# Whose queue carries the negative maxima into the query stacks: SyncE's or ScalarE's

**Profiler page.** How to read it: one execution, slowest core, us unless ns; L and a number is a source line. 1 busy time by engine, 2 the same in 40 slices (tenths; PEclk the granted TensorE clock), 3 DMA queues, 4 the chain that set the end, 5 groups by cost and what they waited for, 6 DMA issues and landing times.

```text
span 989.6 us, 17011 instructions
## 1 busy us (share of the span) xinstructions
PE 856.6 (87%) x5944; PEld 572.4 (58%) x5944; DVE 664.9 (67%) x1574; ACT 429.3 (43%) x624; POOL 237.2 (24%) x279
## 2 busy tenths in 40 slices
PE   3789989898758989887898999979999989999997
PEld 2568787787736878764654554435444445444444
DVE  5653847657577574756267588857888877878961
ACT  3331322323033232222243466535666655666775
POOL 3751725525144242422121011100101000000010
PEclk9799999899869999999768799959999979989999
DMA  9000000000121121231212112211212112111000
GB/s 307 2 0 2 0 2 0 1 1 1 57 93 65 64 82 61 93 123 57 80 56 76 36 61 63 61 33 55 63 37 69 56 41 63 42 42 42 1 2 23
DMA packets 26241, 49.81 MB, mean 50 GB/s; under 512 B 3312, under 2 KB 12272, under 8 KB 25376
## 3 DMA queue, kind: packets, MB, share of 16 engines
q1 hardware_dynamic: 26160, 48.72, 15.6%
HBM read 33.77 MB, written 14.81 MB: 49 GB/s over the span
## 4 chain that ended last, share of the span: by engine, by line
PE 59%; DVE 20%; issue 9%; ACT 4%; DMA 2%; POOL 2%; SPq 0%; DVEq 0%; ACTq 0%; POOLq 0%
PE bank L768 15%; PE bank L728 14%; PE bank L436 11%; PE pairB L436 5%; PE pairA L436 5%; DVE mxp L1165 5%; PE pairB L748 3%; PE pairA L748 2%; DMA qs<-mT 1%; PE bank L777 1%; DVE tg L1028 1%; DVE hr L1033 1%; DVE stat L940 1%; DVE xn L949 1%; DVE hr L1151 1%
## 5 line engine op out<-in xcount | busy, mean ns | idle before, releaser
L1165 DVE TENSOR_REDUCE mxp<-bank 128x1 f32<-128x512 f32 x384 | 243.3, 683 | 36.2 <-PE bank L728 35.1
L728 PE MATMUL bank<-ks,qs 48*128 48x512 f32 (+3 forms) x640 | 236.0, 438 | 34.2 <-DVE mxp L1165 12.8
L915 ACT ACTIVATE pr<-pairA 128x1024 f32<-128x1024 f32 (+1 forms) x160 | 150.3, 939 | 156.8 <-PE pairA L748 155.9
L728 PEld LDWEIGHTS bank<-ks,qs 48*128 48x128 f32 x640 | 112.4, 200 | 146.5 <-issue 137.4
L768 PE MATMUL bank<-pr,vv 128*32 128x256 f32 (+1 forms) x2304 | 181.1, 402 | 0.0
L1304 POOL TENSOR_SCALAR_AFFINE_SELECT pr<-pr 128x256 f32<-128x256 f32 x128 | 51.6, 408 | 459.7 <-ACT pr L915 459.4
L915 ACT ACTIVATE pr<-pairB 128x1024 f32<-128x1024 f32 (+2 forms) x160 | 136.0, 850 | 24.2 <-PE pairB L748 18.6
L1170 DVE CUSTOM_DVE_ANT_0 junk<-bank,cmask 128x128 bf16<-128x128 f32 (+3 forms) x256 | 117.4, 485 | 31.3 <-PE bank L728 30.3
L748 PE MATMUL pairA<-qs,ks 49*128 49x512 f32 (+1 forms) x320 | 106.5, 461 | 7.4 <-DMA qs<-mT 7.2
L768 PEld LDWEIGHTS bank<-pr,vv 128*32 128x32 f32 x2304 | 69.3, 115 | 71.9 <-issue 35.3
L748 PE MATMUL pairB<-qs,ks 49*128 49x512 f32 (+2 forms) x320 | 86.4, 402 | 3.4 <-ACT pr L915 2.5
(11 more groups left out here) (150 smaller groups left out, 1155.0 us busy)
## 6 DMA issues: line engine op xcount, KB each, us to landing
ks<-scr_k SPq DMA_DIRECT2D x16, 392.0 KB
scr_q<-qks SPq DMA_DIRECT2D x24, 256.0 KB
scr_k<-qks SPq DMA_DIRECT2D x24, 256.0 KB
qs<-scr_q SPq DMA_DIRECT2D x64, 96.0 KB
ks<-scr_k SPq DMA_DIRECT2D x16, 294.0 KB
ks<-scr_k SPq DMA_DIRECT2D x16, 196.0 KB
out_y<-yo SPq DMA_DIRECT2D x16, 128.0 KB, 1.7
ks<-scr_k SPq DMA_DIRECT2D x16, 98.0 KB
```

What stands on the lines that cost most here:

```text
L728: pe.matmul(bank_of(step)[:, 0:w], qs[slot][rows, tiles(i)], k_stack(j, p)[rows, c * BLK:c * BLK + w], start=True, stop=True).then_inc(S[" ...
L915: act.activation(pr[:, g % 4, :, off:], gu[g % 2][:, :, off:], ACT.Exp, scale=QK_SCALE)\
L1165: dve.tensor_reduce(to, scores[:], AX_X, ALU.max).then_inc(S["mx_red"], 1)
```

**Old kernel.**

- median of 3 runs: 990.37 us (984.56 to 991.95)
- profiled execution: time, span: 991.33 us, 989.6 us
- mean granted TensorE clock: 0.922
- TensorE matmul busy: 856.6 us (87%)
- VectorE busy: 664.9 us (67%)
- ScalarE busy: 429.3 us (43%)
- GpSimd busy: 237.2 us (24%)
- DMA queue 1: 26160 packets, 48.72 MB, 15.6% of 16 engines

**Task.**

```python
q = (x @ W_q.T).reshape(b, s, N_HEADS, HEAD_DIM).transpose(0, 2, 1, 3)
c_kv = x @ W_dkv.T
k = (c_kv @ W_uk.T).reshape(b, s, N_HEADS, HEAD_DIM).transpose(0, 2, 1, 3)
v = (c_kv @ W_uv.T).reshape(b, s, N_HEADS, HEAD_DIM).transpose(0, 2, 1, 3)
scores = jnp.einsum('bhqd,bhkd->bhqk', q, k)
scores = jnp.where(causal, -jnp.inf, scores)
attn = jax.nn.softmax(scores / np.sqrt(HEAD_DIM).astype(np.float32), axis=-1)
ctx = jnp.einsum('bhqk,bhkd->bhqd', attn, v).transpose(0, 2, 1, 3).reshape(b, s, d)
return ctx @ W_o_w.T + W_o_b
```

**Change tried.** SyncE's branch for the step `mt` is gone. ScalarE, right after the activation that writes `mT`, waits until that write has signalled and then issues the same two DMAs itself. Sizes, sources, targets and semaphores are the same.

```diff
@@ SyncE
-                elif step[0] == "mt":
-                    _, j, p = step
-                    s = j * PAIRS + p
-                    wait(sp, "m_neg", step)
-                    for e in range(2):
-                        sp.dma_start(qs[s % NSTK][64 * e + STACK:64 * e + STACK + 1, :].bitcast(F32),
-                                     mT[TPB * e:TPB * (e + 1), s % 2, :].bitcast(F32)).then_inc(S[f"m_row{s % 2}"], 16)
@@ ScalarE
                     act.activation(mT[:, s % 2, :], bank_of(step)[0:2 * TPB, 0:P], ACT.Copy, scale=-1.0)\
                         .then_inc(S["m_neg"], 1)
+                    wait(act, "m_neg", step)
+                    for e in range(2):
+                        act.dma_start(qs[s % NSTK][64 * e + STACK:64 * e + STACK + 1, :].bitcast(F32),
+                                      mT[TPB * e:TPB * (e + 1), s % 2, :].bitcast(F32)).then_inc(S[f"m_row{s % 2}"], 16)
```

**After the run.** Run time went up by 7.3%.

The kernel after takes 1063.26 us in the median, against 991.16 us for the kernel before: the ratio is 1.0734, with a 95% interval of 1.0655 to 1.0813, slower by about 72 us.

The account below looks back on a forecast made before the run. TensorE was taken to bound the kernel where the change acts. Minus 3 (own queue), plus 2 (ScalarE's hold), plus 1 (later issue) gave no change: 990 us, range 982 to 999, with 0.72 for within 1%.

Parts of the forecast that it names:

- SyncE's side: Block 2 turn: SyncE issues the rows 30 ns after the activation, no load in front; little gain, 2 to 4 us.
- a landing of 3.31 us: TensorE's longest row wait follows it, behind a stack reload on the same queue; perhaps 1 us to gain.
- The thin slack: Block 2: scores start 1.5 us after second issue ends; later issue paid in full, 0 to 3 us lost.
- the slower way: Each of 32 turns: ScalarE's issue starts or lands 0.5 us later; 16 us, 1006 us; slower by over 1%: 0.18.
- ScalarE's hold: Two issues, 1.2 us, in each of 32 turns; nothing lost in blocks 1 to 3, 2 us in block 0.
- The expected gain of a queue of its own: Rows on their own queue: perhaps 1 us off each of TensorE's four row waits, 2 to 4 us gained.

**Why the prediction was wrong.**

The prediction was no change, 990 us; the kernel after took 1063.26 us, 7.3% more.

**The main cause.** A turn is the hand-over of one pair's two rows, and the reload is the four DMAs (976 KB in block 3) that refill a stack of queries and one of keys. In the kernel before, SyncE's own program kept the reload behind the two row DMAs. The change took the rows out of SyncE's program, and with them this hold. In six turns, at full clock, the reload then started 0.74 to 0.93 us behind the first row's issue, while ScalarE was still issuing the second, and the pair of rows landed 5.0 to 6.2 us after the second issue began, where a row copied with next to nothing else under way landed in 1.6 us. TensorE needs it sooner and waited 2.6 to 4.3 us in each. With the rows still issued by ScalarE, but the reload held until they had landed, the kernel took 997.71 us (ratio 1.0047), so that some 68 of the 72 us were gone. With no ScalarE issue at all, but the reload put ahead of the rows on SyncE's one queue, it took 1208.35 us in one execution.

**The step that failed.** The prediction saw SyncE issue the rows 30 ns after the activation and concluded that no load stood in front of them, so SyncE's side could only gain, 2 to 4 us. It didn't ask what stood behind them. The timeline of the kernel before showed it, just behind the rows that it quoted:

```profile
710.78 0.44 PE L748 MATMUL pairB<-qs,ks 49*128 49x128 f32 x2
...
711.64 0.47 SPq L561 DMA_DIRECT2D ks<-scr_k  x1
```

The old pair's last scores were done at 711.22, but the reload began at 711.64, just as the second row's issue had ended at 711.60; so it was the row step that held the reload. What a row behind a reload costs was to be seen there too. The prediction called the wait behind a landing of 3.31 us the longest, and counted it as a gain to be had. TensorE waited 1.8 us there. The longest was 4.3 us, behind a landing of 5.88 us, at the start of block 2, where the plan puts the reload ahead of the rows. It was the picture of what was to come in six more turns.

**The clock was left out.** The prediction priced a late row at its length. The waits for rows grew by 21.3 us (7.2 to 28.5), less than a third of the loss. TensorE's busy time for as many matmuls grew by 61.7 us (856.6 to 918.3). The two together are 7.5 us more than the span grew, as TensorE's other idle time shrank. In or just behind each of the six waits the granted clock fell to 0.50 and stayed there for 10 to 61 us, with TensorE busy; from 700 to 830 us its mean was 0.60, against 0.96 before. Why it stayed low so much longer behind some waits than behind others is open. With the rows back on SyncE and six of them made late by spare copies ahead of them, the reload still behind, the kernel took 1051.62 us: 16.9 us more of waits and 49.6 us more of busy time. The Trainium skill, "TensorE: Matmul & The Clock Gate", section "HAM oscillation — how this bites in real kernels", describes a kernel whose waits for DMAs make TensorE start again cold each time; these traces agree, with 0.50 behind each of the six waits.

**The thin slack was seen and mis-sized.** The prediction noted that the second row's issue ends only 1.5 us before TensorE needs the row, that a delay is paid in full, and named the slower way: each of 32 turns 0.5 us late, 1006 us. The mechanism, a row too late, was right; the reason (a later issue on ScalarE) wasn't: ScalarE issues 30 ns after its activation, in 580 ns, as SyncE did. The rows were some 4 us late in six turns, not 0.5 us in all.

**ScalarE's hold was judged about right.** The prediction put it at 2 us. With that hold in every turn and the order restored the whole kernel is within 0.0 to 1.0% of before. With SyncE carrying the rows and ScalarE issuing spare copies of them it took 1003.98 us, a ratio of 1.0193; why that is more stays open, so a cost of the hold above 2 us is not excluded.

**The expected gain of a queue of its own,** 2 to 4 us off four waits, did not come. Three of the four stand in the kernel after as well: 0.7, 1.8 and 4.3 us before, 0.7, 1.9 and 5.4 us after; the fourth was 0.5 us. In the six turns the rows were alone on ScalarE's queue and yet landed only some 1 to 2.5 us before the last data of the reload. The Trainium skill, "DMA: Bandwidth & Descriptors", section "Issuing engines are not separate DMA queues", says that DMAs of different issuers run on the same 16 DMA engines and interleave, and that a second issuer saves only the time to initiate them. The runs agree that there was no more to gain: with one row on each engine's queue and both issued before the reload, 990.08 us, ratio 0.9997.

**What to carry to other kernels.**

Before you move a small, urgent DMA to another engine's queue, look at what its old place held back: an issue in a static program is also a gate for everything behind it. If the urgent transfer leaves, give the bulk transfer a wait in its stead, or split the urgent ones over both queues so that all are issued before it. And where TensorE is nearly always busy, price a wait of a few microseconds at several times its length: six late rows cost some 55 to 60 us here, with 17 us of waiting.

**What was not expected of the hardware.**

- A pair of 2 KB DMAs on a queue with nothing else on it took 5 to 6.2 us to land when the reload from the other queue was issued within 0.93 us of the first row, while the second was being issued, and did no harm when the reload came 1.8 us or more behind it. With one row from each engine, and both issued 0.17 us before the reload (893.33 and 893.50), there was no wait either. In the kernel before, all on one queue, the reload came 1.24 to 1.32 us behind the first row in nine turns, right behind the second row's issue, and one of them was waited for, 0.5 us. Which resource the late row waits in, the DMA engines or something ahead of them, these traces don't tell.
- The loss limits itself. Of twelve turns ahead of a reload in blocks 2 and 3, nine had their reload held by the row issue in the kernel before. Six of these were hit. In the other three TensorE was still at the low clock of an earlier wait, so that the old pair's last scores and the reload came 2.3 us behind the first row. In the remaining three of the twelve the reload came 2.4 to 2.9 us behind, as it had in the kernel before (2.4 to 3.0 us).
